# Leaf stage of an attention and decision-tree kernel: transposes in fp32, halves taken behind the transpose, work moved between engines

## The edit

The normalised x and the leaves are transposed once, in fp32, and the halves are then taken out of PSUM: the high half by ScalarE, the low half by VectorE, which did it for the leaves in SBUF before; for x GpSimd did it. The transposed x and the transposed leaves have two buffers each. The output bias is added to the leaf values once (their products over the leaves of a row sum to one), where it was added to every tile of x by GpSimd. The statistics run three pairs ahead, no longer two, and the leaf transposes one iteration earlier. In the last attention iterations VectorE loses the normalising of the first pair to ScalarE and takes over one copy of leaf values from it, with the bias added. The order in every engine's list for an iteration is new. The diff, cut to its core:

```diff
@@ -119,8 +119,12 @@
         cxT = v_room[:, 0].rearrange("p a n -> p (a n)")
 
 
-        lT = v_room[:, 1].rearrange("p a n -> p (a n)")
-        lph = bv_room[:].bitcast(F16).rearrange("p (t a m) -> p t a m", t=2, a=2)
+        lT_b = [v_room[:, 1 - n].rearrange("p a n -> p (a n)") for n in range(2)]
+        lpf = xnh[:].rearrange("p t a n -> p (t a n)").bitcast(F32).rearrange("p (n t m) -> p n t m", n=2, t=2)
+        rstd_b = bv_room[:, 0:4].rearrange("p (n t) -> p n t", n=2)
+        shift_b = bv_room[:, 4:12].rearrange("p (n k t) -> p n k t", n=2, k=2)
+        xT_b = [room.rearrange("p (t a n) -> p t a n", t=2, a=2) for room in (
+            xT[:].rearrange("p t n -> p (t n)"), qT[:].rearrange("p n a c t -> p (n a c t)"))]
         ob = wk_f[:].rearrange("p (a t) n -> p a t n", a=2)
         wv_room = wv_f[:].rearrange("p c n -> p (c n)")
...
@@ -551,14 +555,11 @@
             def b_x_T(p):
                 if isinstance(p, int) and p == 0:
                     pe.wait_ge(sub_done, NG * NT)
-                wait(pe, b_xnl, 2 * p + 2)
-                wait(pe, b_xT_ready, p)
+                wait(pe, b_xn, 2 * p + 2)
+                wait(pe, b_xTl, p)
                 for t in range(2):
-                    for a in range(2):
-                        for k in range(KC):
-                            at = (a * KC + k) * P
-                            mm = nc.tensor.transpose(bank[:, t, :].bitcast(F16)[:, at:at + P],
-                                                     xnh[:, t, a, k * P:(k + 1) * P], ident16[:])
+                    for k in range(KC):
+                        mm = nc.tensor.transpose(bank[:, t, k * P:(k + 1) * P], xn[:, t, k * P:(k + 1) * P], ident[:])
                 mm.then_inc(b_xT_mm, 1)
 
             def b_logits(p, par, ts=(0, 1)):
@@ -567,34 +568,33 @@
                     pe.wait_ge(pTl_done, NG * NT - 1)
                 if isinstance(p, int) and p == 1:
                     pe.wait_ge(pTl_done, NG * NT)
-                wait(pe, b_xT_ready, p + 1)
+                wait(pe, b_xTl, p + 1)
                 wait(pe, th_done, p - 1)
                 for t in ts:
                     for n, (a, w) in enumerate(PASSES):
                         for k in range(KC):
-                            at = (a * KC + k) * P
-                            mm = nc.tensor.matmul(bank[:, 2 + par, t * 256:t * 256 + NI], xT[:, t, at:at + P],
+                            mm = nc.tensor.matmul(bank[:, 2 + par, t * 256:t * 256 + NI], xT_b[par][:, t, a, k * P:(k + 1) * P],
                                                   g_s[:, w, k, 0:NI], start=(n == k == 0), stop=(n == 2 and k == KC - 1))
                 if t == 1:
                     mm.then_inc(lg_mm, 1)
 
-            def b_leaf_T(p):
+            def b_leaf_T(p, par):
                 if isinstance(p, int) and p == 0:
                     pe.wait_ge(cxT_ready, NT)
-                wait(pe, lpl_done, p + 1)
-                wait(pe, lT_ready, p)
+                wait(pe, lvl_done, DEPTH * (p + 1))
+                wait(pe, lTl, p)
                 for t in range(2):
-                    for a in range(2):
-                        for c in range(LC):
-                            at = ((t * 2 + a) * LC + c) * P
-                            mm = nc.tensor.transpose(tr_bank[:, at:at + P], lph[:, t, a, c * P:(c + 1) * P], ident16[:])
+                    for c in range(LC):
+                        at = (t * LC + c) * P
+                        mm = nc.tensor.transpose(bank[:, 6, at:at + P], lpf[:, par, t, c * P:(c + 1) * P], ident[:])
                 mm.then_inc(lT_mm, 1)
 
-            def b_mix(p):
+            def b_mix(p, par):
                 at_bank = mix_bank(p)
                 if isinstance(p, int) and p == 0:
                     pe.wait_ge(lo_set[LV_], LC)
-                wait(pe, lT_ready, p + 1)
+                wait(pe, lTl, p + 1)
+                lT = lT_b[par]
                 for t in range(2):
                     if at_bank == 4:
                         wait(pe, ob_done, 2 * p + t - 1)
@@ -608,19 +608,19 @@
             def body_b(j, par, q):
                 if isinstance(j, int) and j == 0:
                     return
-                if has_b(j, -2):
-                    b_leaf_T(j - 2)
                 if has_b(j, 0):
                     b_logits(j, par)
                 if isinstance(j, int) and j == 1:
                     pe.wait_ge(x2_done, NT)
                     max_rows(5, LV_, max_room(5))
+                if has_b(j, -1):
+                    b_leaf_T(j - 1, 1 - par)
                 if has_b(j, 1):
                     b_x_T(j + 1)
                 if isinstance(j, int) and j == 1:
                     max_to_all(5, LV_, max_room(5))
                 if has_b(j, -2):
-                    b_mix(j - 2)
+                    b_mix(j - 2, par)
             iterations_a(pe, body, body_b)
             iterations_b(pe, body_b)
...
-                    if g == 1 and isinstance(i, int) and i in (NT - 2, NT - 1):
+                    if g == 1 and isinstance(i, int) and i in (NT - 2, NT - 1, NT):
                         b_statistics(i - NT + 2)
-                    if g == 2 and isinstance(i, int) and i in (NT - 2, NT - 1):
+                    if g == 2 and isinstance(i, int) and i in (NT - 2, NT - 1, NT):
                         b_aggregate(i - NT + 2)
+                    if g == 3 and isinstance(i, int) and i == NT - 1:
+                        bias_to_leaf_values(0)
+                    if g == 0 and isinstance(i, int) and i == NT:
+                        b_x_low(0, 0)
                 if isinstance(i, int) and i == -2:
                     values()
                 if isinstance(i, int) and i == 0:
                     keys_low(1)
 
+            def bias_to_leaf_values(m):
+
+                dve.wait_ge(bout_in, 16)
+                dve.wait_ge(lv_mm, m + 1)
+                nc.vector.tensor_tensor(lv_f(m), bank[:, (7, 5)[m], :].rearrange("p (a n) -> p a n", a=2),
+                                        bout_r[:].rearrange("p (a n) -> p a n", a=2), ALU.add).then_inc(lv_copied, 1)
+
             def leaf_values_max():
                 dve.wait_ge(lv_copied, 1)
                 step(absmax(LV_, lv_f(0), mybir.AxisListType.XY))
-                dve.wait_ge(lv_mm, LC)
+                bias_to_leaf_values(1)
+                dve.wait_ge(lv_copied, LC)
                 step(absmax(7, lv_f(1), mybir.AxisListType.XY))
                 larger(LV_, 7)
 
...
+            def b_x_low(p, par):
+                wait(dve, b_xTh, p + 1)
+                nc.vector.tensor_tensor(xT_b[par][:, :, 1, :], bank[:, 0:2, :], xT_b[par][:, :, 0, :], ALU.subtract).then_inc(b_xTl, 1)
+
+            def b_leaf_low(p, par, statistics_of=None):
                 if statistics_of is not None:
                     wait(dve, b_stats, 2 * statistics_of + 2)
                     wait(dve, b_shift, 2 * statistics_of)
-                wait(dve, lph_done, p + 1)
-                nc.vector.tensor_tensor(lph[:, :, 1, :], lp[1], lph[:, :, 0, :], ALU.subtract).then_inc(lpl_done, 1)
-
-            def b_leaves(p):
+                wait(dve, lTh, p + 1)
+                lT_v = lT_b[par].rearrange("p (t a n) -> p t a n", t=2, a=2)
+                nc.vector.tensor_tensor(lT_v[:, :, 1, :], bank[:, 6, :].rearrange("p (t n) -> p t n", t=2), lT_v[:, :, 0, :],
+                                        ALU.subtract).then_inc(lTl, 1)
+
+            def b_leaves(p, par):
 
                 wait(dve, fr_done, 2 * p + 2)
                 nc.vector.tensor_scalar(lp[0][:, :, 0:2], fr[:, :, :, 0], ROOT, None, ALU.mult).then_inc(lvl_done, 1)
                 for lv in range(1, DEPTH):
                     n = 2 ** lv
                     wait(dve, lvl_done, DEPTH * p + lv)
-                    dst, src = lp[lv % 2], lp[1 - lv % 2]
+                    if lv == DEPTH - 1:
+                        wait(dve, lT_mm, p - 1)
+                    dst, src = lpf[:, par] if lv == DEPTH - 1 else lp[lv % 2], lp[1 - lv % 2]
                     nc.vector.tensor_tensor(dst[:, :, 0:2 * n].rearrange("p t (n s) -> p t n s", s=2),
                                             src[:, :, 0:n].unsqueeze(3).to_broadcast([P, 2, n, 2]),
                                             fr[:, :, :, n - 1:2 * n - 1].rearrange("p t s n -> p t n s"),
                                             ALU.mult).then_inc(lvl_done, 1)
 
             def body_b(j, par, q):
-                if has_b(j, 2):
-                    b_statistics(j + 2)
-                jq, jp = (q - 1, 0) if par else (q - 2, 1)
-                if has_b(j, -3) and not has_b(j, 2):
-                    b_result(j - 3, jp, jq)
-                if has_b(j, -1):
-                    b_leaf_low(j - 1, j + 2 if has_b(j, 2) else None)
-                if has_b(j, 2):
-                    b_aggregate(j + 2)
-                if has_b(j, -3, 2):
-                    b_result(j - 3, jp, jq)
                 if isinstance(j, int) and j == 1:
```

(161 more changed lines are left out.)

## The computation

```python
x = x + attention(layernorm(x), ctx)            # 4096 rows of 512, 16 heads, 77 keys
q = layernorm(x) @ Wq.T
gate = sigmoid(q @ routers.T)                   # 255 inner nodes of a tree of depth 8
for level in range(8):                          # 256 leaf probabilities per row
    n, half = 2 ** level, 256 // (2 * 2 ** level)
    g = gate[:, n - 1:2 * n - 1]
    lp = lp * repeat(stack([1 - g, g], -1), half)
x = x + (lp @ leaf_values) @ Wout_w.T + Wout_b  # Wout is folded into the leaf values
```

## Baseline

| what | before |
|---|---|
| time, median | 566.27 us |
| the profiled execution, its time and its span | 567.18 us, 565.2 us |
| busy in the span: TensorE, VectorE, ScalarE, GpSimd | 496.4, 479.0, 337.6, 300.5 us |
| from 425 us to the end, mean of one: leaf low half L943, 128x512 | 736 ns |
| there: result L935, 128x512 from PSUM | 735 ns |
| there: GpSimd low half L1268 and bias L1271, 128x512 | 1189 and 1262 to 1372 ns |
| at 480 to 500 us, one iteration on TensorE: 24 logits L576, 12 of the mix L604, 16 fp16 transposes of x L560, 8 of the leaves L590 | 2.78, 2.76, 1.07, 0.61 us |
| there on ScalarE: tanh L1121, copy of 128x1024 L1116, copy of 128x512 L1132 | 0.68, 1.00, 0.58 us |
| in the attention, 3 fp32 transposes L394 | 0.49 us |

### Profiler output for the unedited kernel

The page is one execution under the profiler, slowest core; times in us unless marked ns, Lnnn a source line. Parts: engine busy times, 40 slices in busy tenths (PEclk is TensorE's granted clock), DMA queues, the critical chain, the costliest instruction groups (busy, mean ns, idle before and its releaser), DMA issues.

```text
span 565.2 us, 15849 instructions
## 1 busy us (share of the span) xinstructions
PE 496.4 (88%) x5426; PEld 372.8 (66%) x5426; DVE 479.0 (85%) x1033; ACT 337.6 (60%) x610; POOL 300.5 (53%) x405
## 2 busy tenths in 40 slices
PE   4669699999999999999999999999968778667796
PEld 4257577877877887777787788786645455544562
DVE  2476798989989889999998998999488999999985
ACT  1235566656656666666665666666666766566662
POOL 5214566455455555555545555555676757566550
PEclk9789699999999999999999999999997898997999
DMA  8904920000000000000000000000000101011013
GB/s 286 347 3 95 415 73 2 0 0 0 0 0 0 0 0 0 2 2 2 0 0 0 0 0 0 0 0 2 2 1 1 75 39 75 37 66 45 37 74 150
DMA packets 16244, 25.90 MB, mean 46 GB/s; under 512 B 6283, under 2 KB 9995, under 8 KB 15320
## 3 DMA queue, kind: packets, MB, share of 16 engines
q1 hardware_dynamic: 15928, 25.53, 12.5%
q10 hardware_dynamic: 288, 0.00, 0.0%
HBM read 16.83 MB, written 8.39 MB: 45 GB/s over the span
## 4 chain that ended last, share of the span: by engine, by line
PE 49%; DVE 30%; issue 11%; ACT 5%; DMA 2%; DVEq 1%; SPq 1%; POOL 1%; ACTq 0%; POOLq 0%
PE bank L430 15%; DVE wv_f L953 11%; PE bank L455 7%; PE bank L394 6%; PE bank L406 5%; PE bank L381 5%; DVE cT L802 4%; DVE df L774 3%; ACT pr L1028 3%; DVE st L919 2%; PE bank L419 2%; DVE wk_f L935 2%; PE bank L604 2%; DMA ident<-in_eye 2%; PE bank L576 2%
## 5 line engine op out<-in xcount | busy, mean ns | idle before, releaser
L1028 ACT ACTIVATE pr<-df,dq 128x308 f32<-128x308 f32 x128 | 70.7, 553 | 74.2 <-DVE df L774 74.1
L430 PE MATMUL bank<-xT,wq_s 128*128 128x128 f16 x1536 | 102.3, 220 | 1.8 <-ACT xT L1022 1.7
L455 PE MATMUL bank<-wo_s,v_room 128*128 128x512 f16 x384 | 93.2, 379 | 1.2 <-ACT v_room L1045 1.1
L430 PEld LDWEIGHTS bank<-xT,wq_s 128*128 128x128 f16 x1536 | 89.3, 98 | 2.4 <-ACT xT L1022 1.3
L953 DVE TENSOR_TENSOR wv_f<-wv_f 128x8 f32<-128x8 f32 (+6 forms) x112 | 81.7, 729 | 3.9
L1214 POOL TENSOR_TENSOR cxh<-cx,cxh 128x256 f16<-128x256 f32 x64 | 43.2, 675 | 65.7 <-ACT cxh L1040 65.6
L381 PE MATMUL bank<-kd,qT 128*128 128x308 f16 x384 | 72.4, 298 | 4.5 <-DVE kd L694 3.9
L1034 ACT ACTIVATE pT<-bank 103x384 f16<-103x384 f32 x128 | 62.8, 491 | 21.6 <-PE bank L394 15.5
L394 PE MATMUL bank<-ident,pr 128*103 128x128 f32 x384 | 65.4, 280 | 10.9 <-ACT pr L1028 10.7
L604 PE MATMUL bank<-lv_s,v_room 128*128 128x512 f16 x192 | 51.3, 424 | 24.9 <-DVE wk_f L935 23.2
L780 DVE TENSOR_TENSOR pT<-bank,pT 103x384 f16<-103x384 f32 x128 | 69.4, 542 | 4.3 <-ACT pT L1034 4.1
(11 more groups left out here) (106 smaller groups left out, 881.7 us busy)
## 6 DMA issues: line engine op xcount, KB each, us to landing
out_x<-wk_f SPq DMA_DIRECT2D x15, 512.0 KB, 2.6
xs<-in_x SPq DMA_DIRECT2D x7, 1024.0 KB, 10.9
wk_f<-in_W_K SPq DMA_DIRECT2D x4, 256.0 KB, 4.7
wq_f<-in_W_Q SPq DMA_DIRECT2D x1, 1024.0 KB, 7.9
wv_f<-in_W_V SPq DMA_DIRECT2D x1, 1024.0 KB, 9.5
xs<-in_x SPq DMA_DIRECT2D x2, 512.0 KB, 10.4
wo_f<-in_W_O SPq DMA_DIRECT2D x1, 1024.0 KB, 12.4
fq_f<-in_Wq SPq DMA_DIRECT2D x1, 1024.0 KB, 12.1
```

The lines of the kernel that those rows point to most:

```text
L430: mm = nc.tensor.matmul(qw_bank[:, m * P:(m + 1) * P], wq_s[:, w, k, m * P:(m + 1) * P], xT[:, 0, at:at + P], start=(n == k == 0), stop=(n ...
L455: mm = nc.tensor.matmul(qw_bank, cxT[:, at:at + P], wo_s[:, w, k, :], start=(k == a == w == 0), stop=(k == KC - 1 and w == 1))
L1028: nc.scalar.activation(pr[:, g % 2, 0:GS], df[:, g % 2, :], ACT.Exp, scale=dq[:, DQ_EXP:DQ_EXP + 1]).then_inc(exp_done, 1)
```

## Measured

The kernel now needs 3.6% more time.

The changed kernel takes 588.59 us (median of four runs, 585.6 to 589.33) against 567.44 us (four runs) for the kernel before; the ratio, estimated from all these runs, is 1.0356, with a 95% interval of 1.0326 to 1.0385. It was to become 20 us faster and became 21 us slower.

A forecast was written before the change was run, and what follows sets the result against it. VectorE was taken to bound the leaf stage; without GpSimd's large instructions a new loop of 8.0 us an iteration, plus 4 us of scaling, makes 144.3 us 124, 20 less: 547 us, 8 in 10 between 539 and 555.

The forecast's parts named there:

- 22 to 24 us of gain: Steady leaf-stage iterations: the gain expected there, from 9.6 us an iteration before to 8.0.
- the loop that was predicted: Leaf stage: logits, both transposes, high half, VectorE's list up to the leaves' low half, mix one iteration later; 16.0 us for two iterations.
- 2.6 was predicted: Leaf stage, VectorE: the seven leaf products need 2.6 us with GpSimd idle, against 6.35 before.
- the estimate of 1.3 to 1.5: VectorE's new low half of x, 128x1024 from PSUM: estimated 1.3 to 1.5 us, from two half-size results of 0.735 each.
- VectorE's shorter list: VectorE's work per leaf iteration: gains about 3.9 us, pays the new low half of x, falls to about 7.3 us.
- TensorE's four terms: TensorE's list per leaf iteration, near 7.3 us: 2.8 logits, 2.8 mix, 1.3 for eight fp32 transposes, 0.6 for four.
- The loop's sum: Leaf stage, two iterations: 2.8 + 0.6 + 1.3 + 1.1 + 7.4 + 2.8 = 16.0 us.
- the slower case of 575 us: Leaf stage with TensorE's clock at 0.75 for much of it: 10.2 us an iteration, about 575 us.
- the main sum: First to last pair's leaf products: 144.3 us becomes 124 at 8.0 an iteration plus 4 for scaling; 20 us less.
- 4 us to the scaling of the leaf values: Start of the leaf stage: scaling the leaf values adds 4 us.
- under 1 us of gain to its end: End of the leaf stage: it gains under 1 us.
- The slower side that was named: Leaf stage: slower if TensorE, with little slack, gets the lower clock for much of it; slower by over 0.5% with 0.03.

## Review

### Why the prediction was wrong

**Main cause.** The changed kernel's order made a ring of waits through TensorE, ScalarE and VectorE, which took the place of VectorE's list as the bound of an iteration. The leaf transposes go into one PSUM bank, so those of a pair must wait until VectorE has taken the low half of the pair before from it, and that low half is VectorE's last large work of an iteration. The new list of TensorE puts the transposes of the next pair's x behind the leaf transposes, and behind the leaf transposes (0.63 us) and those of x (1.04) follow, each behind the one before, by a wait or in VectorE's list, the high half of x (1.02), its low half (1.23), the leaf products (0.16 + 1.66 + 0.69), the result (1.40), the statistics (1.27) and again a leaf low half (0.69): 9.70 us from one to the next at TensorE's full clock and 11.08 partly at the lower one. The iteration went from 9.72 to 10.05 us. With a second bank for the leaf transposes alone it fell to 7.73 us and the kernel to 549.3 us; with one bank, but the work on the next x ahead of that on the leaves in TensorE's and ScalarE's lists, to 7.72 us and 549.78 us. Beside these the kernel before took 569.25 us. Of some 41 us between the forecast and the measured time, 27 to 29 lie in 14 steady iterations, where 22 to 24 us of gain did not come and 4.7 were lost; most of the rest lies in the two ends of the leaf stage.

**The step that failed.** The prediction let the leaf transposes run straight behind the logits and made only the mix, one iteration later, wait for the leaf low half: 16.0 us for two iterations, 8.0 for one. It put the wait of the leaf transposes for the low half of the pair before at nothing, though it stands in the diff, as their second wait (`wait(pe, lTl, p)`). TensorE idled 3.08 us for it in an iteration at the full clock, and it makes a loop of 9.70 us that is one iteration long and not two. With the second bank, which takes this wait away, the chain of waits ran through the loop that was predicted, 14.97 us for two iterations; the mean iteration took 7.73 us. With the second bank and the two ends reordered the kernel took 542.35 us, inside the predicted range of 539 to 555: the costs in the sum were about right, the path was not.

**What was right.** VectorE did bound the stage before: from 440 to 520 us it was busy for 9.60 to 9.72 of every 10 us. That GpSimd's large instructions stretch its leaf products is borne out by both traces, though no run changes this alone. In the changed kernel, without them, the seven took 2.35 us for 6.35. In the kernel before, the last pair's seven ran with GpSimd idle and took 2.39:

```profile
553.04 2.39 DVE L953 TENSOR_TENSOR wv_f<-wv_f 128x8 f32<-128x8 f32 x7
```

From the first small scaling to the end of the last product it took 2.58 us in the changed kernel, where 2.6 was predicted. The Trainium skill, SBUF — State Buffer, section "SBUF: two separate sides", says that VectorE and GpSimd share one pair of ports as an exclusive lock, which a VectorE instruction with two SBUF inputs takes against a GpSimd instruction that reads SBUF, so that whichever starts second blocks. The traces agree: the leaf products, with two inputs in SBUF, got shorter, while two statistics, with one input each, took 1.28 us beside a GpSimd subtraction of 0.68 us (at 403.00 and 403.61 us before the change) and 1.27 with GpSimd idle. The low half of x took 1.23 us, a little under the estimate of 1.3 to 1.5. VectorE's shorter list was simply not what the iteration waited for any more: after the change it was busy for 6.84 of every 10 us.

**Slips in the sums.** TensorE's four terms, 2.8, 2.8, 1.3 and 0.6 us, add up to 7.5 and not to 7.3; measured they were 7.2, as the eight transposes of x took 1.04 and not 1.3. The loop's sum takes the high half as 1.1 and VectorE's list as 7.4, where the text before it has 1.0 and 7.3. And the slower case of 575 us leaves out the 4 us for the scaling of the leaf values that the main sum has; with them it is 579. None of these turns the forecast.

**The ends.** The prediction gave 4 us to the scaling of the leaf values at the start of the leaf stage and under 1 us of gain to its end. From the leaf values' first matmul to the second pair's logits the kernel lost 6.7 us (29.0 for 22.3), behind the last logits 8.0 (25.1 for 17.1). At the start the new VectorE work that TensorE waits for stood behind attention work in VectorE's list; at the end the last pair's branch factors and leaf low half stood behind work for earlier pairs. With these orders alone put right the stretches took 23.1 and 17.6 us and the kernel 574.08 us. The prediction's sum follows only the steady iteration's order and not how the first and the last pair go through it.

**The slower side that was named.** It was to come from TensorE being granted the lower clock. The clock did fall, to between 0.78 and 0.88 in nine of the twelve stretches of ten microseconds from 430 to 550 us, in which TensorE idled some 1.3 to 3.1 us an iteration for the leaf low half. An estimate from the mean iteration of 10.05 us and the 9.70 at the full clock puts its cost at some 5 us in 14 iterations. It was not the main cause: with the second bank alone TensorE waits 1.25 us for the leaf low half in an iteration at most, the clock is 1.00 from 440 to 540 us, and even at the full clock the ring would have cost 9.70 us an iteration, as much as before the change.

**What stays open.** Up to the first matmul of the leaf values, at the end of the attention, the profiled executions differ by 3 us (389.1 to 392.1) among kernels that hardly differ there. Of the 21.6 us between the two spans 2.2 lie there, and nothing that ran assigns them to the change.

### What to carry to other kernels

Shortening the fullest engine's list gives nothing if a ring of waits through all engines is as long as the old list: for every wait in a new order, write down which instruction of which iteration releases it, and follow it until it comes back to the same instruction. A wait for a single buffer does its harm through what stands behind it in the list: either a second buffer or moving the independent work ahead of it, in every list that the ring runs through, cuts the ring, and here each gave some 39 us (588.59 to 549.3 and 549.78). Follow the first and the last item through the new order as well, since with 16 items the two ends were two thirds of the measured loss (14.7 of 21.6 us).

### What was unexpected of the hardware

TensorE's lower clock doesn't follow from the length of an idle alone. After the same 3.11 us of idle the first half of the first pair's logits took 2.56 us in the changed kernel, 2.72 with the transposes of x put first, and 1.47 with the second bank for the leaf transposes. Of the ring's iterations some ran at the full clock (9.70 us) and some partly at the lower one (11.08 us), each behind an idle of about 3 us for the leaf transposes (3.08 and 2.96). What decides between them no run here shows.
